# A recommendation tower on one core: transposing x on VectorE instead of TensorE, with other replica rows, stores and start-up order

## The chip, the cores and the metric

The kernel runs on one core of one Trainium2 chip. The metric is the device time of one execution in microseconds (us), taken as the median of several runs.

## The reference

For 1024 samples, 32 fields of 32 numbers each are gathered from 32 tables. The result x (1024 samples, 32 fields, 32 dims) goes through two layers of a compressed interaction network and then through a small dense tower, all in float32:

```
x0 = prev = stack(tables[f][ids[:, f]])              # (1024, 32, 32)
for W in (filter_0, filter_1):                       # 32*32 x 128, 32*128 x 128
    z = einsum('bhd,bmd->bhmd', x0, prev)            # all products of field pairs
    prev = relu(einsum('bpd,pn->bnd', z, W))         # (1024, 128, 32)
    outs.append(prev)
h = concat([concat(outs).sum(-1), dense_ctx], 1)     # (1024, 272)
y = relu(relu(h @ W_top1 + b1) @ W_top2 + b2) @ W_top3
```

## The kernel before

**Tiling.** The samples come in 8 blocks of 128. A block has 32 dims. A *slot* is one dim of one block (256 slots), a *tile* is 4 dims of one block (64 tiles, 512 columns each: 4 dims x 128 samples), so a tile has four slots, called dd = 0 to 3 below.

**Layer 1, per tile.** The first filter is folded by symmetry, so that only field pairs (h, h + s) with s = 0 to 16 are needed. `place_r` (L278, ScalarE) copies x, repeated over the partitions, from `x_rep[.., 0, :]` to the PSUM bank L1_BANK. Five `z1_chunk` operations (L382, VectorE) multiply it by shifted copies of x, `x_rep[.., 1 + n, :]`; the first four hold 4 shifts x 32 fields = 128 rows, the fifth holds shift 16 three times (96 rows), of which `half_high` (L287, ScalarE) and `half_low` (L392, VectorE) make high and low float32r parts. `l1_full` (L495) and `l1_half` (L499) on TensorE multiply by the filter. `relu1` (ScalarE), `p_low` and `sum1` (VectorE) take the result out of L1_BANK as p_hi, p_lo and a running sum.

**Layer 2, per slot.** TensorE forms eight banks of products p x w1, each of three float32r matmuls (L505 to L507). Four banks go to ScalarE (`scale_bank`, 16 operations at L305, two slots ahead), whose results GpSimd adds up (`fold_products`, L213); four go to VectorE (`multiply_add`, 16 operations at L427), which starts from GpSimd's `fold`. Each of the two engines has a ring of three PSUM banks: TensorE may write bank n for VectorE once `mac` says that bank n - 3 has been used. `merge` and `sum2` finish a slot within the next one.

**How x gets its layout.** GpSimd gathers the 32 fields of a block by indirect DMA (L208), with samples on the partitions. `order_by_dim` (L265, ScalarE, once a block) rewrites `emb` as `emb_df`, dim by dim. For each tile `turn_x` (L481, TensorE) transposes 128x128 (4 dims x 32 fields) into a corner of L1_BANK, three tiles ahead, at the third bank of slot dd = 1; it must wait until `sum1` has left that bank. `take_x` (L272, ScalarE) copies it to `x_t`. `replicate` (L180), on SyncE's DMA queue, stores it to `x_dram` in DRAM by eight DMAs of 16 KB, waits for them, waits until tile t - 2 has used its `x_rep` buffer, and loads six replicas into `x_rep`, of 128 rows of 2 KB (the sixth of 96). Each load is described with the copies (shifts) outermost and the fields inside:

```
sp.dma_start(x_rep[0:copies * FIELDS, t % 2, n, :],
             bass.AP(x_dram, first * row + t * COLS, [[step, copies], [row, FIELDS], [1, COLS]]))
```

**Order of the work.** Every engine's order is written out by hand as a loop over the slots g. VectorE does `p_low` and `sum1` of tile t + 1 in dd = 1 (at q = 2 and q = 5 of its 16 multiply-adds), the five `z1_chunk` of tile t + 2 in dd = 2 (at q = 1, 3, 6, 9, 12) and `half_low` at q = 5 of dd = 3. ScalarE does `relu1` in dd = 0, `take_x` and `place_r` in dd = 1 after its third and fourth bank, `half_high` in dd = 2 after its fourth. TensorE does L1 matmuls in dd = 3 and dd = 0, and `turn_sum2` (L527), once a block, behind `turn_x`. At the start VectorE adds the two halves of the first filter (L368), makes its low part (L370), the low part of the second filter (L374) and those of the context (L377, L379), then begins with the z1 chunks; the first 32 gathers run on GpSimd meanwhile, and 32 more (block 1) follow two to a slot in slots 0 to 15.

Of the kernel before, what the change touches and what calls it, by code (L numbers as in the profile page):

```python
# [12 lines left out]
P = 128  # L13
FIELDS = 32
# [22 lines left out]
HALF = FIELDS // 2  # L37
Z1_OPS = SHIFTS + 1
# [10 lines left out]
def build_dlrm(nc, ctx_t, ids, tables, w_top1, b_top1, w_top2, b_top2, w_top3, filt0, filt0_t, filt1, ident, out):  # L49
    es = ExitStack()  # L50
    with es:
# [6 lines left out]

        x_dram = nc.dram_tensor("x_by_field", (2 * FIELDS, TILES * COLS), F32)
# [39 lines left out]
        xt_ps = ps[:, L1_BANK, 0:P]  # L99
        s2_ps = ps[:, L1_BANK, P:2 * P]  # L100
# [14 lines left out]
        emb_by_dim = sem("emb_by_dim")  # L115
        x_turned = sem("x_turned")
        x_taken = sem("x_taken")
# [30 lines left out]
        STORES = 2 * D_TILE  # L148
        REPS = SHIFTS + 2

# [7 lines left out]

        block = es.enter_context(nc.Block())

        @block.sync
        def _(sp):
# [3 lines left out]
            sp.dma_start(w0_in[:, 1, :, :], filt0_t).then_inc(w0_loaded, 16)  # L166
            sp.dma_start(w1_raw, filt1).then_inc(w1_loaded, 16)
# [12 lines left out]
            def replicate(t):  # L180
# [10 lines left out]
                row = TILES * COLS  # L191
                for n in range(REPS):
                    first = 0 if n == 0 else S_CHUNK * (n - 1)
                    copies = S_CHUNK if n <= SHIFTS else 3
                    step = row if 0 < n <= SHIFTS else 0
                    sp.dma_start(x_rep[0:copies * FIELDS, t % 2, n, :],  # L196
                                 bass.AP(x_dram, first * row + t * COLS,
                                         [[step, copies], [row, FIELDS], [1, COLS]])).then_inc(rep_in[t % 2], 16)

            for t in range(TILES):  # L200
                replicate(t)
# [54 lines left out]
        def _(act):  # L256
# [3 lines left out]
            nc.scalar.activation(w0_lhh[:], w0_in[0:96, 0, SHIFTS, :], ACT.Copy).then_inc(w0_hi_ready, 1)  # L260
# [4 lines left out]
            def order_by_dim(k):  # L265
                act.wait_ge(gathered[k % 3], 16 * FIELDS * (k // 3 + 1))
                if k >= 2:
                    act.wait_ge(x_turned, T_BLOCK * (k - 1))
                nc.scalar.activation(emb_df[:, k % 2, :, :], emb[:, k % 3, :, :].rearrange("p f d -> p d f"),  # L269
                                     ACT.Copy).then_inc(emb_by_dim, 1)  # L270

            def take_x(t):  # L272
                act.wait_ge(x_turned, t + 1)
                if t >= 2:
                    act.wait_ge(x_stored, 16 * STORES * (t - 1))
                nc.scalar.activation(x_t[:, t % 2, :], xt_ps, ACT.Copy).then_inc(x_taken, 1)
# [37 lines left out]
            order_by_dim(0)  # L314
            for t in range(3):
                take_x(t)
# [46 lines left out]
        def _(dve):  # L363
            nc.vector.memset(ctx_in[:], 0.0).then_inc(ctx_clear, 1)
            nc.vector.memset(wc_in[:], 0.0).then_inc(ctx_clear, 1)
            dve.wait_ge(w0_loaded, 32)
# [3 lines left out]
            nc.vector.tensor_tensor(w0_lhh[0:32, :], w0_sum[0:32, SHIFTS, :], w0_lhh[0:32, :].bitcast(F32),  # L370
                                    ALU.subtract).then_inc(w0_lo_ready, 1)
# [9 lines left out]

            def z1_chunk(t, n):  # L382
# [5 lines left out]
                rows = slice(0, P if n < SHIFTS else 96)  # L388
# [238 lines left out]
```

## Time and profile before

| what | value |
|---|---|
| time, median of 3 runs | 1876.88 us (1875.71 to 1877.93) |
| the profiled execution's own time | 1877.48 us |
| its span, first to last instruction | 1875.7 us |
| mean granted TensorE clock | 0.995 |
| TensorE (PE) busy | 1736.5 us, 93% |
| VectorE (DVE) busy | 1535.6 us, 82% |
| GpSimd (POOL) busy | 1399.2 us, 75% |
| ScalarE (ACT) busy | 1285.4 us, 69% |
| share of PE in the chain that ended last | 81%, VectorE 10% |

Times in the timelines count from the start of the span. The duration printed for a matmul includes its way through the array, so that matmuls overlap in print: in a run of them the next starts 0.23 us after the one before (512 columns, float32r). Operations of VectorE and ScalarE overlap in print by about 0.09 us in the same way. "x4" after a row means that so many instructions of one form have been merged. What stands in brackets is the engine's idle time before the row and the work that ended it.

### The profile page before, as it was taken

How to read it: one execution, taken by the hardware profiler on the slowest of the kernel's cores; microseconds unless marked ns; L12 is line 12 of the kernel's file. 1: busy time of each engine (PE TensorE's matmuls, PEld its weight loads, DVE VectorE, ACT ScalarE, POOL GpSimd, SP SyncE). 2: the span in 40 equal slices, each digit the busy share in tenths (PEclk: the TensorE clock that was granted, in tenths of full speed). 3: DMA queues.
4: the chain of work that ended last, by engine and by line, in shares of the span. 5: the costliest groups of instructions: out<-in, count | busy, mean ns of one | idle time of the engine just before them, and what ended most of it. 6: DMA issues, size and time to landing. Idle time of an engine off the chain costs nothing.

```text
span 1875.7 us, 27920 instructions
## 1 busy us (share of the span) xinstructions
PE 1736.5 (93%) x6872; PEld 1268.9 (68%) x6872; DVE 1535.6 (82%) x5127; ACT 1285.4 (69%) x4387; POOL 1399.2 (75%) x1044
## 2 busy tenths in 40 slices
PE   0389999999999999999999999999999999999998
PEld 0167777777777777777777777777777777777773
DVE  1169888888988898898888888888988898888881
ACT  1167777777777777677777777777777777777772
POOL 7079978777887887787788778877877876666670
PEclk9989999999999999999999999999999999999999
DMA  3222122122212221221221122222221211111100
GB/s 103 72 70 63 59 70 65 58 65 70 57 61 68 67 61 60 70 60 61 66 71 54 61 70 67 59 62 71 60 60 66 70 55 58 68 60 59 60 1 0
DMA packets 85190, 115.19 MB, mean 61 GB/s; under 512 B 16065, under 2 KB 37185, under 8 KB 84898
## 3 DMA queue, kind: packets, MB, share of 16 engines
q1 hardware_dynamic: 76834, 109.20, 16.7%
q0 software_dynamic: 8192, 4.21, 2.9%
q8 instruction: 54, 0.88, 0.2%
q14 instruction: 110, 0.90, 0.1%
HBM read 104.96 MB, written 8.39 MB: 60 GB/s over the span
## 4 chain that ended last, share of the span: by engine, by line
PE 81%; DVE 10%; issue 3%; POOL 2%; DMA 1%; SPq 1%; ACT 0%; DVEq 0%; POOLq 0%
PE ps L505 23%; PE ps L507 22%; PE ps L506 21%; PE ps L495 12%; DVE acc L427 7%; POOL emb L209 2%; DVE sum_wide L411 2%; PE ps L488 1%; PE ps L499 1%; DMA x_rep<-x_by_field 1%; PE ps L579 1%; DVE sum_rows L446 1%; SPq L196 1%; DMA x_by_field<-x_t 0%; SPq L186 0%
## 5 line engine op out<-in xcount | busy, mean ns | idle before, releaser
L305 ACT ACTIVATE scaled<-ps,emb 128x128 f32<-128x128 f32 x4096 | 1144.2, 373 | 289.3 <-PE ps L507 285.5
L427 DVE SCALAR_TENSOR_TENSOR acc<-ps,emb,acc 128x128 f32<-128x128 f32 x3328 | 954.9, 345 | 173.1 <-PE ps L507 170.5
L505 PE MATMUL ps<-w_lo,p_hi 128*128 128x512 f32 x2048 | 923.2, 451 | 10.5 <-ACT scaled L305 7.1
L216 POOL TENSOR_TENSOR scaled<-scaled 128x1024 f32<-128x1024 f32 x256 | 614.6, 2401 | 343.5 <-ACT scaled L305 342.4
L507 PE MATMUL ps<-w_hi,p_lo 128*128 128x512 f32 x2048 | 802.2, 392 | 0.0
L506 PE MATMUL ps<-w_hi,p_hi 128*128 128x512 f32 x2048 | 801.7, 391 | 0.0
L505 PEld LDWEIGHTS ps<-w_lo,p_hi 128*128 128x128 f32 x2048 | 386.8, 189 | 195.0 <-issue 62.5
L506 PEld LDWEIGHTS ps<-w_hi,p_hi 128*128 128x128 f32 x2048 | 385.6, 188 | 123.5 <-issue 60.5
L507 PEld LDWEIGHTS ps<-w_hi,p_lo 128*128 128x128 f32 x2048 | 384.6, 188 | 84.6
L219 POOL TENSOR_TENSOR scaled<-scaled 128x512 f32<-128x512 f32 x256 | 331.4, 1295 | 20.1
L209 POOL DMA_INDIRECT emb<-table,ids_sb x256 | 254.3, 993 | 48.7 <-issue 19.2
L495 PE MATMUL ps<-z,w_in 128*128 128x512 f32 x512 | 265.6, 602 | 26.1 <-DVE z L389 26.1
L389 DVE TENSOR_TENSOR z<-ps,x_rep 128x512 f32<-128x512 f32 (+1 forms) x320 | 217.7, 682 | 60.3 <-ACT ps L285 60.3
L224 POOL TENSOR_TENSOR fold<-scaled 128x256 f32<-128x256 f32 x256 | 189.5, 740 | 20.1
L427 DVE SCALAR_TENSOR_TENSOR acc<-ps,emb,fold 128x128 f32<-128x128 f32 x512 | 155.3, 345 | 43.8 <-PE ps L507 39.8
L291 ACT ACTIVATE half_hl<-z 96x512 fp32r<-96x512 f32 x64 | 40.5, 633 | 151.2 <-DVE z L389 151.2
L495 PEld LDWEIGHTS ps<-z,w_in 128*128 128x128 f32 x512 | 98.3, 192 | 51.6 <-issue 30.5
L488 PE MATMUL ps<-eye,emb_df 128*128 128x128 f32 x64 | 19.7, 308 | 93.9 <-ACT emb_df L269 50.5
L427 DVE SCALAR_TENSOR_TENSOR ps<-ps,emb,acc 128x128 f32<-128x128 f32 x256 | 89.6, 350 | 0.0
L488 PEld LDWEIGHTS ps<-eye,emb_df 128*128 128x128 f32 x64 | 9.0, 141 | 118.4 <-issue 117.1
L433 DVE TENSOR_TENSOR ps<-ps,acc 128x128 f32<-128x128 f32 x256 | 74.0, 289 | 0.0
L446 DVE SCALAR_TENSOR_TENSOR sum_rows<-ps,sum_rows 128x128 f32<-128x128 f32 x248 | 70.0, 282 | 0.0
(45 smaller groups left out, 391.3 us busy)
## 6 DMA issues: line engine op xcount, KB each, us to landing
x_rep<-x_by_field SPq DMA_DIRECT2D x320, 256.0 KB
x_rep<-x_by_field SPq DMA_DIRECT2D x64, 192.0 KB
x_by_field<-x_t SPq DMA_DIRECT2D x512, 16.0 KB
emb<-table,ids_sb POOLq DMA_INDIRECT x256, 4.9
scaled<-filt SPq DMA_DIRECT2D x1, 2048.0 KB, 10.0
t_w<-w_top SPq DMA_DIRECT2D x2, 512.0 KB, 10.2
w_in<-filt SPq DMA_DIRECT2D x1, 320.0 KB, 3.3
w_in<-filt_t SPq DMA_DIRECT2D x1, 320.0 KB, 3.6
```

What stands on the lines that cost most here:

```text
L209: nc.gpsimd.indirect_dma_start(emb[:, k % 3, f, :], None, tables[f], bass.IndirectOffsetOnAxis(ids_sb[:, k, f:f + 1].bitcast(U32), 0)).the ...
L216: nc.gpsimd.tensor_tensor(scaled[:, s, 0:8, :], scaled[:, s, 0:8, :], scaled[:, s, 8:16, :], ALU.add).then_inc(halved, 1)
L219: nc.gpsimd.tensor_tensor(scaled[:, s, 0:4, :], scaled[:, s, 0:4, :], scaled[:, s, 4:8, :], ALU.add).then_inc(halved, 1)
L224: nc.gpsimd.tensor_tensor(fold[:, s, :, :], scaled[:, s, 0:2, :], scaled[:, s, 2:4, :], ALU.add).then_inc(folded, 1)
L305: one = nc.scalar.activation(scaled[:, g % 3, H_BANK * c + j, :], ps[:, A_AT + n % A_RING, j * N2:(j + 1) * N2], ACT.Copy, scale=field_sca ...
L389: nc.vector.tensor_tensor(z1[rows, n, :], ps[rows, L1_BANK, :], x_rep[rows, t % 2, 1 + n, :], ALU.mult).then_inc(z1_ready, 1)
L427: nc.vector.scalar_tensor_tensor(to, ps[:, D_AT + n % D_RING, j * N2:(j + 1) * N2], field_scalar(g, H_BANK * (A_BANKS + c) + j), before, A ...
L446: nc.vector.scalar_tensor_tensor(rows, chains_end(g), 0.0, rows, ALU.max, ALU.add).then_inc(summed, 1)
L495: nc.tensor.matmul(ps[:, L1_BANK, :], w0_in[:, 0, n, :], z1[:, n, :], start=(n == 0), stop=False)
L505: nc.tensor.matmul(to, p_hi[:, t % 2, cols], w1_lo[:, c, :], start=True, stop=False)
L506: nc.tensor.matmul(to, p_hi[:, t % 2, cols], w1_hi[:, c, :], start=False, stop=False)
L507: return nc.tensor.matmul(to, p_lo[:, t % 2, cols], w1_hi[:, c, :], start=False, stop=True)
```

## The change

x is transposed by VectorE in 32x32 squares: `turn_x` now issues four `transpose` operations a block, each of 8 dims x 32 fields (128x256), straight from `emb` into `x_t` (partition = 32 x group of samples + field), in block k - 1 at q = 10 of the slots (tile 4, dd 1), (4, 3), (5, 0) and (5, 1). `order_by_dim`, `take_x`, TensorE's `turn_x` and the semaphores between them are gone. A tile is stored by two DMAs of 64 KB, with the four groups of samples outermost in DRAM; columns in `x_dram` are now in the order (group, dim, sample), and `z1_chunk` puts them back into (dim, group, sample) with its output pattern. The rows of a replica are ordered (field, shift): the DRAM pattern has the 32 fields outermost. All six replicas have 128 rows; the filter's arrays are laid out anew, with an extra chunk (0.38 MB instead of 0.32 MB each) and a mask for the low part. The first tile's replicas are issued half on SyncE's and half on ScalarE's queue. The four transposes of block 0 stand before the low part of the second filter (L374) on VectorE. `place_r` comes one bank later (dd = 2, after the first bank), `half_high` too (dd = 3, after the first), `turn_sum2` goes to dd = 2, and the z1 chunks to q = 2, 5, 8, 11, 13.

```diff
@@ SyncE @@
+            sp.dma_start(mask[:], mask0).then_inc(w0_loaded, 16)
...
+        def replicate(queue, t, n):
+            first = 0 if n == 0 else S_CHUNK * (n - 1)
+            step = ROW if 0 < n <= SHIFTS else 0
+            queue.dma_start(x_rep[:, t % 2, n, :],
+                            bass.AP(x_dram, first * ROW + t * COLS, [[ROW, FIELDS], [step, S_CHUNK], [1, COLS]])
+                            ).then_inc(rep_in[t % 2], 16)
...
-                sp.wait_ge(x_taken, t + 1)
+                sp.wait_ge(x_turned, TURNS * k + TURNS * d // DIM + 1)
                 for copy in range(2):
-                    for d in range(D_TILE):
-                        at = t * COLS + d * P
-                        sp.dma_start(x_dram[copy * FIELDS:(copy + 1) * FIELDS, at:at + P],
-                                     x_t[d * FIELDS:(d + 1) * FIELDS, t % 2, :]).then_inc(x_stored, 16)
+                    sp.dma_start(bass.AP(x_dram, copy * FIELDS * ROW + t * COLS, [[P, GROUPS], [ROW, FIELDS], [1, P]]),
+                                 x_t[:, k % 2, d:d + D_TILE, :].rearrange("p d r -> p (d r)")).then_inc(x_stored, 16)
...
+            for t in range(TILES):
+                store_x(t)
                 sp.wait_ge(x_stored, 16 * STORES * (t + 1))
                 if t >= 2:
                     sp.wait_ge(z1_ready, Z1_OPS * (t - 1))
+                for n in range(REPS // 2 if t == 0 else REPS):
+                    replicate(sp, t, n)
@@ ScalarE @@
-            order_by_dim(0)
-            for t in range(3):
-                take_x(t)
+            act.wait_ge(x_stored, 16 * STORES)
+            for n in range(REPS // 2, REPS):
+                replicate(act, 0, n)
             place_r(0)
...
-                    if dd == 1 and c == 2:
-                        if t + 3 < TILES:
-                            take_x(t + 3)
+                    if dd == 2 and c == 0:
                         if t % T_BLOCK == 0 and t:
                             take_sum2(block_of(t) - 1)
-                    if dd == 1 and c == 3 and t + 2 < TILES:
-                        place_r(t + 2)
-                    if dd == 2 and c == 3 and t + 2 < TILES:
+                        if t + 2 < TILES:
+                            place_r(t + 2)
+                    if dd == 3 and c == 0 and t + 2 < TILES:
                         half_high(t + 2)
-                if dd == 3 and t % T_BLOCK == T_BLOCK - 4 and t + 4 < TILES:
-                    order_by_dim(block_of(t + 4))
@@ VectorE @@
+            def turn_x(k, n):
+                d = slice(n * DIM // TURNS, (n + 1) * DIM // TURNS)
+                dve.wait_ge(gathered[k % 3], 16 * FIELDS * (k // 3 + 1))
+                if k >= 2:
+                    dve.wait_ge(x_stored, 16 * STORES * T_BLOCK * (k - 1))
+                nc.vector.transpose(x_t[:, k % 2, d, :],
+                                    emb[:, k % 3, :, d].rearrange("p f d -> p d f")).then_inc(x_turned, 1)
+
+            for n in range(TURNS):
+                turn_x(0, n)
             dve.wait_ge(w1_hi_ready, 1)
...
-                nc.vector.tensor_tensor(z1[rows, n, :], ps[rows, L1_BANK, :], x_rep[rows, t % 2, 1 + n, :],
+                nc.vector.tensor_tensor(z1[:, n, :].rearrange("p (d g r) -> p g d r", d=D_TILE, g=GROUPS),
+                                        by_group(ps[:, L1_BANK, :]), by_group(x_rep[:, t % 2, 1 + n, :]),
                                         ALU.mult).then_inc(z1_ready, 1)
...
+                    if q == 10 and block_of(t) + 1 < BLOCKS and (t % T_BLOCK, dd) in ((4, 1), (4, 3), (5, 0), (5, 1)):
+                        turn_x(block_of(t) + 1, ((4, 1), (4, 3), (5, 0), (5, 1)).index((t % T_BLOCK, dd)))
@@ TensorE @@
-            for t in range(3):
-                turn_x(t)
...
-                    if dd == 1 and c == 2:
-                        if t + 3 < TILES:
-                            turn_x(t + 3)
-                        if t % T_BLOCK == 0 and t:
-                            turn_sum2(block_of(t) - 1)
+                    if dd == 2 and c == 0 and t % T_BLOCK == 0 and t:
+                        turn_sum2(block_of(t) - 1)
```

## Rows read from the trace of the kernel before

**Rows 1.** Page of the profile, part 1: engine, busy us (share of span), instructions.

```profile
PE 1736.5 (93%) x6872; PEld 1268.9 (68%) x6872; DVE 1535.6 (82%) x5127; ACT 1285.4 (69%) x4387; POOL 1399.2 (75%) x1044
```

**Rows 2.** Timeline of PE in one tile: start us, length us, engine, line, operation [idle before <-releaser].

```profile
1218.37 1.02 PE L495 MATMUL ps<-z,w_in 128*128 128x512 f32 x2
...
1232.81 0.39 PE L507 MATMUL ps<-w_hi,p_lo 128*128 128x512 f32 x1
1233.90 0.30 PE L488 MATMUL ps<-eye,emb_df 128*128 128x128 f32 x1 [0.70 <-DVE sum_wide L411]
1233.95 0.48 PE L505 MATMUL ps<-w_lo,p_hi 128*128 128x512 f32 x1
...
1244.67 0.50 PE L505 MATMUL ps<-w_lo,p_hi 128*128 128x512 f32 x1
...
1245.47 1.02 PE L495 MATMUL ps<-z,w_in 128*128 128x512 f32 x2
```

**Rows 3.** Timeline of VectorE (DVE) in the same tile.

```profile
1230.51 0.61 DVE L427 SCALAR_TENSOR_TENSOR acc<-ps,emb,fold 128x128 f32<-128x128 f32 x2 [0.23 <-PE ps L507]
...
1233.07 0.68 DVE L411 SCALAR_TENSOR_TENSOR sum_wide<-ps,sum_wide 128x512 f32<-128x512 f32 x1
1233.66 1.64 DVE L427 SCALAR_TENSOR_TENSOR acc<-ps,emb,acc 128x128 f32<-128x128 f32 x6
1235.63 0.87 DVE L427 SCALAR_TENSOR_TENSOR acc<-ps,emb,acc 128x128 f32<-128x128 f32 x3 [0.33 <-PE ps L507]
...
1237.01 0.61 DVE L427 SCALAR_TENSOR_TENSOR acc<-ps,emb,fold 128x128 f32<-128x128 f32 x2 [0.25 <-PE ps L507]
...
1237.73 0.68 DVE L389 TENSOR_TENSOR z<-ps,x_rep 128x512 f32<-128x512 f32 x1
...
1244.27 0.34 DVE L427 SCALAR_TENSOR_TENSOR ps<-ps,emb,acc 128x128 f32<-128x128 f32 x1
```

**Rows 4.** Timeline of ScalarE (ACT) in the same tile.

```profile
1235.95 0.62 ACT L285 ACTIVATE ps<-x_rep 128x512 f32<-128x512 f32 x1
```

**Rows 5.** Timeline of all engines, from the start of the span.

```profile
5.99 0.89 DVE L368 TENSOR_TENSOR w_in<-w_in 128x640 f32<-128x640 f32 x1 [3.52 <-DMA w_in<-filt_t]
6.02 0.95 POOL L209 DMA_INDIRECT emb<-table,ids_sb  x1 [0.30 <-issue]
...
16.86 4.41 DVE L374 TENSOR_TENSOR w_lo<-scaled,w_hi 128x4096 fp32r<-128x4096 f32 x1
17.26 4.83 POOL L209 DMA_INDIRECT emb<-table,ids_sb  x1 [0.30 <-issue]
...
48.38 1.94 ACT L269 ACTIVATE emb_df<-emb 128x1024 f32<-128x1024 f32 x1 [30.30 <-DMA emb<-table,ids_sb]
...
51.25 3.58 SPq L186 DMA_DIRECT2D x_by_field<-x_t  x8
...
55.90 7.85 SPq L196 DMA_DIRECT2D x_rep<-x_by_field  x6
...
74.87 0.60 ACT L285 ACTIVATE ps<-x_rep 128x512 f32<-128x512 f32 x1 [18.62 <-DMA x_rep<-x_by_field]
...
87.11 0.47 PE L505 MATMUL ps<-w_lo,p_hi 128*128 128x512 f32 x1 [1.50 <-DVE p_lo L399]
...
94.96 0.60 ACT L285 ACTIVATE ps<-x_rep 128x512 f32<-128x512 f32 x1 [2.64 <-DMA x_rep<-x_by_field]
```

**Rows 6.** Windows, whole core: us; busy of PE, PEld, DVE, ACT, POOL; PEclk, DMA share, GB/s.

```profile
0.00:10.00 10.00, 0.00 (x0) 0.00 (x0) 2.29 (x3) 1.28 (x1) 5.30 (x10) 1.00 0.82 291
56.00:75.00 19.00, 0.00 (x0) 0.00 (x0) 0.00 (x0) 0.38 (x2) 0.00 (x0) 1.00 0.25 86
```

**Rows 7.** Timeline of GpSimd (POOL) in the first five tiles.

```profile
120.41 2.41 POOL L216 TENSOR_TENSOR scaled<-scaled 128x1024 f32<-128x1024 f32 x1
...
211.89 2.39 POOL L216 TENSOR_TENSOR scaled<-scaled 128x1024 f32<-128x1024 f32 x1
```

**Rows 8.** Timeline of PE at the end of a block of eight tiles.

```profile
1206.81 0.30 PE L527 MATMUL ps<-eye,sum_rows 128*128 128x128 f32 x1 [0.41 <-ACT x_t L276]
```

More of the change, by code:

```diff
@@ L37 @@
 HALF = FIELDS // 2
+GROUPS = P // 32
+TURNS = 4
 Z1_OPS = SHIFTS + 1
@@ L46, with build_dlrm @@
 D_RING, D_AT = 3, 5
-def build_dlrm(nc, ctx_t, ids, tables, w_top1, b_top1, w_top2, b_top2, w_top3, filt0, filt0_t, filt1, ident, out):
+def build_dlrm(nc, ctx_t, ids, tables, w_top1, b_top1, w_top2, b_top2, w_top3, filt0, filt0_t, mask0, filt1, ident, out):
     es = ExitStack()
@@ L146, in build_dlrm @@
         y_out = sem("y_out")
-        STORES = 2 * D_TILE
+        STORES = 2
         REPS = SHIFTS + 2
+        ROW = TILES * COLS
         def block_of(t):
@@ L190, in replicate @@
                     sp.wait_ge(z1_ready, Z1_OPS * (t - 1))
[L191 to L201, printed above, removed]
+                for n in range(REPS // 2 if t == 0 else REPS):
+                    replicate(sp, t, n)
             sp.wait_ge(t_act, 14)
@@ L369, in _ @@
             dve.wait_ge(w0_hi_ready, 1)
-            nc.vector.tensor_tensor(w0_lhh[0:32, :], w0_sum[0:32, SHIFTS, :], w0_lhh[0:32, :].bitcast(F32),
-                                    ALU.subtract).then_inc(w0_lo_ready, 1)
+            nc.vector.scalar_tensor_tensor(w0_lhh[0:64, :], w0_lhh[0:64, :].bitcast(F32), mask[0:64, :],
+                                           w0_sum[0:64, SHIFTS + 1, :], ALU.mult, ALU.add).then_inc(w0_lo_ready, 1)
+            def turn_x(k, n):
[7 more added lines that the diff above has]
+                turn_x(0, n)
             dve.wait_ge(w1_hi_ready, 1)
@@ L380, in _, with by_group @@
                                     ALU.subtract).then_inc(ctx_lo, 1)
+            def by_group(columns):
+                return columns.rearrange("p (g d r) -> p g d r", g=GROUPS, d=D_TILE)
             def z1_chunk(t, n):
@@ L599 @@
     w = a["L0_rec_filter_0"].reshape(FIELDS, FIELDS, N1)
-    filt0 = np.zeros((P, SHIFTS + 1, N1), np.float32)
-    filt0_t = np.zeros((P, SHIFTS + 1, N1), np.float32)
-    for s in range(HALF + 1):
-        for h in range(FIELDS if s < HALF else HALF):
-            for copy in ((s % S_CHUNK,) if s < HALF else range(3)):
-                row, chunk = copy * FIELDS + h, s // S_CHUNK
-                filt0[row, chunk] = w[h, (h + s) % FIELDS]
-                if s:
-                    filt0_t[row, chunk] = w[(h + s) % FIELDS, h]
+    filt0 = np.zeros((P, SHIFTS + 2, N1), np.float32)
+    filt0_t = np.zeros((P, SHIFTS + 2, N1), np.float32)
+    mask0 = np.zeros((P, 1), np.float32)
+    for h in range(FIELDS):
+        for s in range(HALF):
+            row, chunk = S_CHUNK * h + s % S_CHUNK, s // S_CHUNK
+            filt0[row, chunk] = w[h, (h + s) % FIELDS]
+            if s:
+                filt0_t[row, chunk] = w[(h + s) % FIELDS, h]
+    for h in range(HALF):
+        low, high, last = S_CHUNK * h, S_CHUNK * h + 1, S_CHUNK * (h + HALF)
+        for row, chunk in ((low, SHIFTS), (high, SHIFTS), (last, SHIFTS), (low, SHIFTS + 1)):
+            filt0[row, chunk], filt0_t[row, chunk] = w[h, h + HALF], w[h + HALF, h]
+        mask0[low], mask0[high] = -1.0, 1.0
     filt1 = a["L0_rec_filter_1"].reshape(FIELDS, N1, N2).transpose(1, 0, 2).reshape(N1, FIELDS * N2)
@@ L623 @@
     build_dlrm(nc, d["ctx_t"], d["ids_in_dram"], [d[f"table_{f}"] for f in range(FIELDS)], d["w_top1"], d["b_top1"],
-               d["w_top2"], d["b_top2"], d["w_top3"], d["filt0"], d["filt0_t"], d["filt1"], d["ident"], out)
+               d["w_top2"], d["b_top2"], d["w_top3"], d["filt0"], d["filt0_t"], d["mask0"], d["filt1"], d["ident"], out)
     r = run_bass_kernel_spmd(nc, [arrays], core_ids=[0])
```

59 lines of the change are left out of this document (17 added, 42 removed).

## The prediction

> **What bounds the kernel now.** I read the page's busy shares first, then the chain of waits, then the timelines of one tile and of the first 120 us. TensorE is busy 93% of the span, VectorE 82%, GpSimd 75%, ScalarE 69% [rows 1]: TensorE is nearly the bound, so what counts is where it stands still. A tile lasts 27.10 us (1218.37 to 1245.47, the same matmul one tile later) [rows 2]. In it TensorE has one large stop. The matmul at 1232.81 should be followed 0.23 us later; the next product begins at 1233.95, so 0.91 us go, and the row between them is the transpose of x, held by VectorE's `sum1` (L411), which ends at 1233.75 [rows 2, 3]. A second, small stop ends at 1244.67, 0.06 us after VectorE's last multiply-add of slot dd = 2 ends at 1244.61: there TensorE waits for the ring of three banks [rows 2, 3]. VectorE in turn has hardly any idle time between 1230.51 and 1244.61, 0.33 and 0.25 us before two starts, both times because TensorE had stopped [rows 3]. So from dd = 1 to the end of dd = 2 VectorE is as near the bound as TensorE, and this decides how much of the 0.91 us comes back.
>
> The start is another stage. Nothing is multiplied for layer 2 before 87.11 us, and 18.97 us of that are six replica loads (55.90 to 74.87) [rows 5].
>
> **Steady tiles, the gain.** Removed from TensorE: 64 transposes and their waits; from ScalarE: 64 copies and 8 reorderings, which hid in its idle time (it is 69% busy) [rows 1]. Take the ring as a loop. TensorE's part, from its release at 1244.67 to VectorE's next start of dd = 1 at 1230.51 + 27.10 = 1257.61, is 12.94 us and does not change. VectorE's part of dd = 1 is 1237.01 - 1230.51 = 6.50 us, less two idle gaps, each with 0.09 of overlap that unbroken work would have (1233.75 against 1233.66): 6.50 - 0.42 - 0.34 = 5.74. Its dd = 2 takes 1244.61 - 1237.01 = 7.60, wherever in it the five z1 chunks stand. With 0.06 for the hand-over the new tile is 12.94 + 5.74 + 7.60 + 0.06 = 26.34 us, 0.76 less than now. TensorE runs 0.91 earlier but then waits about 0.7 us for VectorE's last bank of dd = 2 instead of 0.1: most of the stop is gained, the rest becomes a wait for L427. If VectorE were no limit, the gain would be the whole 0.91 and the small stop with it, some 1.04; if the moved copies delay the first chunk it would be less, say 0.4.
>
> **Where it does not count.** In the first 16 slots GpSimd issues two gathers a slot and runs without a pause: 13 slots from 120.41 to 211.89, 7.04 us each, 28.1 a tile, longer than the 27.10 of the others [rows 7]. There a faster TensorE gains nothing; whatever the start gives is carried through unchanged. The last three tiles had no transpose. That leaves tiles 5 to 60: 56 x 0.76 = 42.6 us. At seven block ends the transpose of `sum2`, which waited 0.41 us for `take_x` and then cost 0.30 [rows 8], moves into the new wait for VectorE: 7 x 0.71 = 5.0 us. Its cover is that wait; without it some 0.3 us each would return.
>
> **What VectorE gets.** Four 128x256 transposes a block. The trace has none. From below, 256 contiguous columns at the rate of L374, 4.41 us for 4096, are 0.28, with 0.06 of overhead 0.33 us; nothing excludes that price. The nearest row is the strided read of the same `emb` by ScalarE, 1.94 us for 1024 columns: 0.49, with overhead 0.55 [rows 5]. From above I take twice that, 1.1. I choose 0.6 us, near the strided row, for the pattern is the same. Those in dd = 3 and dd = 0 lie in VectorE's idle time behind TensorE; the two in dd = 1 stand in the loop above: 7 blocks x 2 x 0.6 = 8.4 us lost. Queued behind each are six multiply-adds, for which TensorE's ring waits.
>
> The z1 chunks keep 512 columns at 0.68 us [rows 3]; runs of 32 numbers in the output are taken as free, and 128 rows instead of 96 too. `place_r` now follows one bank later than its 1235.95 [rows 4]; the first chunk comes one multiply-add later and, with dd = 2 starting at about 1236.3, at 1237.3. I see half a microsecond of play. `half_high` moves behind a bank, which fills part of the time that ScalarE waits for the chunks. Both at nothing; without that play, each 0.1 us of waiting costs 6 us over 60 tiles.
>
> **The start.** Four terms.
> - Gathers. The one at 17.26 took 4.83 us instead of the 0.95 of the one at 6.02, while L374 ran from 16.86 to 21.27 on VectorE [rows 5]. L374 now comes after the gathers: 3.9 us. Against it speaks L368 at 5.99, beside which the gather at 6.02 kept its 0.95; so the bounds are 0 and 3.9, and I take 3.9, for the long one ends 0.82 us, about a gather, after L374. L374 and the context's parts, some 6.4 us, then run while stores and loads are under way (10 us): nothing, but on the path if those take under 6 us.
> - Reordering, transpose and copy, 48.38 to 51.25 = 2.87 us, become one transpose and a hand-over, 0.7: 2.2 us.
> - Stores, 51.25 to 55.90 = 4.65 us, eight of 16 KB. Now two of 64 KB whose outermost DRAM dimension is 4. I take 3.5 (two issues 0.9, 131 KB at 86 GB/s 1.5, landing 1.1): 1.1 us; between -1 and 2.
> - Replicas. In 56 to 75 us the DMA engines were busy 0.25 of the time at 86 GB/s, exactly 4 of 16 engines; in the first 10 us, with loads whose rows are partitions, 0.82 at 291 GB/s [rows 6]. The loads of `x_rep` have 4 copies outermost; with 32 fields outermost I expect all 16. 1.57 MB at 4 x 86 GB/s is 4.6 us; with issue and landing 7.0, instead of 18.97: 12.0 us. Bounds: 18.97 (no gain) and 6.
>
> The sum is 19.2 us at the first product. ScalarE then waited 2.64 us more for the second tile's replicas (94.96) [rows 5], which will be long there: 21.8 us. A drop of the clock behind that pause may lessen; I count nothing.
>
> The Trainium skill, "DMA: Bandwidth & Descriptors", on why a DMA increments its semaphore by 16, says that a transfer is split over the largest number up to 16 that divides the slowest dimension of both sides. The quarter of the engines agrees with it; by it the new loads get 16 and the new stores 4, and the sum stays as it is. The Trainium skill, in the same page under "Latency and other measured facts", speaks against this change: rows of DRAM whose pitch is a large power of two lose up to half the rate. `x_dram` has a pitch of 128 KiB; halving 344 GB/s would add 4.6 us to the first load, and the sum would be that much higher. No run before shows it.
>
> **Sum.** 21.8 + 42.6 + 5.0 - 8.4 = 61.0 us off the profiled execution's 1877.5 gives 1816.5. That execution is 0.6 above the median of 1876.9, so about 1816.
>
> **Rivals.**
> - VectorE takes back much of it: the transposes cost 1.1 us or are held up by GpSimd. One in dd = 1 falls beside L216, 2.4 us long [rows 7]; held for all of it, 14 x 2.4 = 34 us instead of 8.4: 1842. At 1.1 us each, 1823. Against: single-input operations of VectorE show no such waits here.
> - TensorE is the only bound: 1.04 a tile, 56 x 0.28 = 16 us more: 1800.
> - The change does not do what it says at the start: the loads stay at a quarter of the engines, or the strides spoil them. Without the 12.0 and 2.6 us it is 1831. In steady tiles the loads are needed only a tile later, so nothing more is lost.
> - Slower than before: the permuted output of the z1 chunks runs at a strided rate. All five stand in VectorE's loop, so x us more each costs 5x a tile, 60 tiles: it decides from 61/300 = 0.20 us. At the strided row's rate a chunk would be 1.0 instead of 0.6 us: 5 x 0.4 x 60 = 120 us, 1936. Against: whole runs of 32 numbers.
>
> **Chances.** Forecast 0.50, VectorE takes back 0.18, TensorE alone 0.13, start unchanged 0.14, slower 0.05. A difference within 0.2% (about what a measurement of this kernel can tell from none) would need two of these to cancel the gain: 0.01, out of the forecast's share. Range: the low end is TensorE alone with transposes at 0.33 us, 1796; the high end is the held transposes, 1842, with the 3.9 us of the gathers not gained, 1846. Left out are the slower case and mixtures.
>
> **What would show it.** Right: no L488; a tile of 26.3 us; TensorE's stop in dd = 1 gone and one of about 0.7 us, released by L427, in dd = 3; VectorE transposes of 0.5 to 0.7 us; DMA share of the first loads far above 0.25; first product near 68 us; no gather of 4.8 us. Wrong: z1 rows longer than 0.70 us, transposes over 1 us, VectorE waiting for `place_r`, or a tile still near 27.

## The result, and the profile after

| | before | changed |
|---|---|---|
| time, median | 1877.41 us (1875.71 to 1878.07) | 1818.38 us (1817.68 to 1819.20) |
| ratio, 95% interval | | 0.9687 (0.9674 to 0.9701) |
| the profiled execution's own time | 1877.48 us | 1818.83 us |

The changed kernel is 59.0 us faster. The profiled executions differ by 58.65 us; the two traces say where that lies.

Page of the profile after, part 1 (against [rows 1]), and below it the shares of the chain of work that ended last:

```profile
PE 1709.8 (94%) x6808; PEld 1270.7 (70%) x6808; DVE 1542.5 (85%) x5159; ACT 1272.1 (70%) x4315; POOL 1393.3 (77%) x1044
...
PE 51%; DVE 36%; issue 10%; POOL 2%; ACT 1%; DMA 1%; DVEq 0%; ACTq 0%; SPq 0%
```

TensorE has lost its 64 transposes of x, VectorE has 32 instructions more. In the chain TensorE's share fell from 81% to 51% and VectorE's rose from 10% to 36%: the time is now set by both in turn.

**Start or steady tiles?** One instruction far behind the start separates them: `relu1` of tile 6, then that of the last tile. ScalarE's timeline before, then after:

```profile
248.51 0.61 ACT L297 ACTIVATE p_hi<-ps 128x512 fp32r<-128x512 f32 x1
...
1797.74 0.61 ACT L297 ACTIVATE p_hi<-ps 128x512 fp32r<-128x512 f32 x1
```

```profile
226.77 0.62 ACT L286 ACTIVATE p_hi<-ps 128x512 fp32r<-128x512 f32 x1
...
1739.90 0.61 ACT L286 ACTIVATE p_hi<-ps 128x512 fp32r<-128x512 f32 x1
```

By tile 6 the changed kernel is 21.7 us ahead, by the last tile 57.8: 36.1 us come from the tiles between (1549.23 us before, 1513.13 after).

**A steady tile**, PE's timeline after (against [rows 2]), and VectorE's over the same stretch (against [rows 3]):

```profile
1199.24 1.02 PE L487 MATMUL ps<-z,w_in 128*128 128x512 f32 x2
...
1223.95 0.39 PE L499 MATMUL ps<-w_hi,p_lo 128*128 128x512 f32 x1
1224.86 0.50 PE L497 MATMUL ps<-w_lo,p_hi 128*128 128x512 f32 x1 [0.52 <-DVE ps L428]
...
1225.66 1.02 PE L487 MATMUL ps<-z,w_in 128*128 128x512 f32 x2
```

```profile
1211.46 0.61 DVE L428 SCALAR_TENSOR_TENSOR acc<-ps,emb,fold 128x128 f32<-128x128 f32 x2 [0.24 <-PE ps L499]
...
1217.19 0.61 DVE L428 SCALAR_TENSOR_TENSOR acc<-ps,emb,fold 128x128 f32<-128x128 f32 x2
...
1218.16 0.69 DVE L389 TENSOR_TENSOR z<-ps,x_rep 128x512 f32<-128x512 f32 x1
...
1224.43 0.37 DVE L428 SCALAR_TENSOR_TENSOR ps<-ps,emb,acc 128x128 f32<-128x128 f32 x1
```

From 1199.24 to 1225.66 are 26.42 us (26.40 in the mean of such tiles, 27.10 before). The stop in dd = 1 is gone. A new one stands behind 1223.95: the next matmul would follow 0.23 us later and follows 0.91 later, 0.06 us after VectorE's multiply-add ends at 1224.80. So 0.68 us are lost there, and between 1211.46 and 1224.80 VectorE has no idle time in brackets.

**Tiles that hold a transpose.** `relu1` of four tiles in a row, and the group of the transposes (line, engine, operation, shapes, count | busy us, mean ns | idle before):

```profile
412.25 0.62 ACT L286 ACTIVATE p_hi<-ps 128x512 fp32r<-128x512 f32 x1
...
439.22 0.62 ACT L286 ACTIVATE p_hi<-ps 128x512 fp32r<-128x512 f32 x1
...
466.17 0.61 ACT L286 ACTIVATE p_hi<-ps 128x512 fp32r<-128x512 f32 x1
...
492.54 0.61 ACT L286 ACTIVATE p_hi<-ps 128x512 fp32r<-128x512 f32 x1
```

```profile
L365 DVE STREAM_TRANSPOSE x_t<-emb 128x256 f32<-128x256 f32 x32 | 20.3, 643 | 26.7 <-DMA emb<-table,ids_sb 26.7
```

The steps are 26.97, 26.95 and 26.37 us: the two tiles with a transpose in dd = 1 cost 0.6 us more (0.54 over the other blocks, 26.94). One transpose takes 643 ns, at most 662.

**The start** (against [rows 5, 6]): timeline of all engines, then two windows (us, busy of PE, PEld, DVE, ACT, POOL, clock, DMA share, GB/s): the stores' end and the loads, and the middle of the loads.

```profile
7.22 0.96 DVE L353 TENSOR_TENSOR w_in<-w_in 128x768 f32<-128x768 f32 x1 [4.74 <-DMA mask<-mask]
7.29 1.70 POOL L212 DMA_INDIRECT emb<-table,ids_sb  x1 [0.30 <-issue]
...
45.29 2.08 DVE L365 STREAM_TRANSPOSE x_t<-emb 128x256 f32<-128x256 f32 x4 [26.72 <-DMA emb<-table,ids_sb]
45.93 1.25 SPq L195 DMA_DIRECT2D x_by_field<-x_t  x2
...
49.26 1.88 SPq L164 DMA_DIRECT2D x_rep<-x_by_field  x3
49.27 2.16 ACTq L164 DMA_DIRECT2D x_rep<-x_by_field  x3
...
56.96 0.60 ACT L274 ACTIVATE ps<-x_rep 128x512 f32<-128x512 f32 x1 [37.30 <-DMA x_rep<-x_by_field]
...
68.94 0.47 PE L497 MATMUL ps<-w_lo,p_hi 128*128 128x512 f32 x1 [1.50 <-DVE p_lo L400]
...
73.92 0.72 ACT L274 ACTIVATE ps<-x_rep 128x512 f32<-128x512 f32 x1
```

```profile
48.00:56.00 8.00, 0.00 (x0) 0.00 (x0) 5.58 (x3) 0.00 (x0) 0.00 (x0) 1.00 0.60 202
...
52.00:54.00 2.00, 0.00 (x0) 0.00 (x0) 1.61 (x2) 0.00 (x0) 0.00 (x0) 1.00 1.01 364
```

Loads: 49.26 to 56.96 = 7.70 us instead of 18.97. In the middle of the loads all 16 DMA engines are busy, at 364 GB/s. First product of layer 2 at 68.94 instead of 87.11, 18.2 us earlier. The second tile's `place_r` (73.92) waits for nothing.

### The profile page after: what moved, and what is told of

Read it like the earlier page. It is cut to its first block, busy times and chain, and to the rows that moved or that the text cites. A ratio compares the mean times of both kernels' runs of the same rounds, so it can differ in the third digit from the quotient of the medians.

```text
span 1817.0 us, 27208 instructions
## 1 busy us (share of the span) xinstructions
PE 1709.8 (94%) x6808; PEld 1270.7 (70%) x6808; DVE 1542.5 (85%) x5159; ACT 1272.1 (70%) x4315; POOL 1393.3 (77%) x1044
## 4 chain that ended last, share of the span: by engine, by line
PE 51%; DVE 36%; issue 10%; POOL 2%; ACT 1%; DMA 1%; DVEq 0%; ACTq 0%; SPq 0%
DVE acc L428 24%; PE ps L497 13%; PE ps L487 12%; PE ps L499 12%; PE ps L498 12%; DVE z L389 6%; DVE ps L428 2%; POOL emb L212 2%; DVE sum_wide L412 2%; DVE sum_rows L447 1%; DVE ps L434 1%; PE ps L491 1%; PE ps L565 1%; ACT scaled L294 1%; PE ps L559 0%
## 5 line engine op out<-in xcount | busy, mean ns | idle before, releaser
L294 ACT ACTIVATE scaled<-ps,emb 128x128 f32<-128x128 f32 x4096 | 1163.1, 372 | 339.1 <-PE ps L499 337.1
L497 PE MATMUL ps<-w_lo,p_hi 128*128 128x512 f32 x2048 | 913.3, 446 | 40.7 <-DVE ps L428 32.1
L212 POOL DMA_INDIRECT emb<-table,ids_sb x256 | 246.7, 964 | 48.9 <-issue 20.7
L389 DVE TENSOR_TENSOR z<-ps,x_rep 128x512 f32<-128x512 f32 x320 | 219.6, 688 | 9.8 <-ACT ps L274 9.6
L280 ACT ACTIVATE half_hl<-z 128x512 fp32r<-128x512 f32 x64 | 40.3, 630 | 109.7 <-DVE z L389 109.7
L274 ACT ACTIVATE ps<-x_rep 128x512 f32<-128x512 f32 x64 | 39.6, 619 | 38.4 <-DMA x_rep<-x_by_field 37.3
L395 DVE TENSOR_TENSOR half_hl<-z,half_hl 64x512 fp32r<-64x512 f32 x64 | 51.6, 806 | 3.3 <-ACT half_hl L280 1.4
```

What stands on the lines that cost most here:

```text
L212: nc.gpsimd.indirect_dma_start(emb[:, k % 3, f, :], None, tables[f], bass.IndirectOffsetOnAxis(ids_sb[:, k, f:f + 1].bitcast(U32), 0)).the ...
L294: one = nc.scalar.activation(scaled[:, g % 3, H_BANK * c + j, :], ps[:, A_AT + n % A_RING, j * N2:(j + 1) * N2], ACT.Copy, scale=field_sca ...
L389: nc.vector.tensor_tensor(z1[:, n, :].rearrange("p (d g r) -> p g d r", d=D_TILE, g=GROUPS), by_group(ps[:, L1_BANK, :]), by_group(x_rep[: ...
L497: nc.tensor.matmul(to, p_hi[:, t % 2, cols], w1_lo[:, c, :], start=True, stop=False)
```

## The experiments

Each kernel is the changed one with one edit, except the first, which is the kernel before with one edit. Experiment 10 joins three of the edits. Ratios are to the kernel before, on the same chip, with 95% intervals. Differences from the changed kernel (1818.38 us) are partly between chips, on which the kernel before took 1876.67 to 1877.72 us, so they are good to about 1 us.

**1. Is it VectorE's transpose, or where the wait stood?** The kernel before, with TensorE still transposing, but one bank behind the slot dd = 1, and `place_r`, `half_high` and the chunks where the change has them (the first condition stands twice: for `take_x` on ScalarE and `turn_x` on TensorE):

```diff
-                    if dd == 1 and c == 2:
+                    if dd == 2 and c == 0:
...
-                    if dd == 1 and c == 3 and t + 2 < TILES:
-                    if dd == 2 and c == 3 and t + 2 < TILES:
+                    if dd == 3 and c == 0 and t + 2 < TILES:
...
-                        if dd == 2 and q in (1, 3, 6, 9, 12):
+                        if dd == 2 and q in (2, 5, 8, 11, 13):
```

> The kernel before, with TensorE still transposing x, but each transpose, its copy and the placing of R one and a half banks later (dd = 2, behind the first bank), half_high and the z1 chunks where the changed kernel has them. Start unchanged. Theory (the loop through VectorE from dd = 1 to the end of dd = 2 is the bound; what cost time was where TensorE's transpose waited for sum1, not that TensorE did it): the transpose fits into the 0.7 us that TensorE has to spare before VectorE's last bank of dd = 2, a tile falls from 27.10 to 26.4 us, no tile is longer for transposes on VectorE, total 1877 - 56 x 0.7 - 3 = about 1835. Rival (TensorE's own work is the bound, so the transposes must leave it): a tile stays above 26.7 us and the total above 1850.

Measured: 1839.73 us, ratio 0.9801 (0.9784 to 0.9817), against 1876.67 for the kernel before. PE's timeline:

```profile
1193.88 1.02 PE L495 MATMUL ps<-z,w_in 128*128 128x512 f32 x2
...
1211.04 0.39 PE L507 MATMUL ps<-w_hi,p_lo 128*128 128x512 f32 x1
1211.27 0.27 PE L488 MATMUL ps<-eye,emb_df 128*128 128x128 f32 x1
1211.29 0.48 PE L505 MATMUL ps<-w_lo,p_hi 128*128 128x512 f32 x1
1211.61 0.40 PE L506 MATMUL ps<-w_hi,p_hi 128*128 128x512 f32 x1
...
1218.65 0.39 PE L507 MATMUL ps<-w_hi,p_lo 128*128 128x512 f32 x1
1219.51 0.50 PE L505 MATMUL ps<-w_lo,p_hi 128*128 128x512 f32 x1 [0.46 <-DVE ps L427]
...
1220.31 1.02 PE L495 MATMUL ps<-z,w_in 128*128 128x512 f32 x2
```

The tile is 26.43 us with the transpose on TensorE. Where it waits for nothing the transpose costs 0.11 us: without it L506 would start at 1211.04 + 2 x 0.23 = 1211.50, and it starts at 1211.61. The stop at the end of dd = 2 is there too (1218.65 to 1219.51). From `relu1` of tile 6 to that of the last tile this kernel takes 1513.15 us (247.30 to 1760.45), the changed one 1513.13. So 36.9 of the 59 us come from placing the transpose behind `sum1`, whichever engine does it; moving it to VectorE is worth nothing in the steady tiles taken together: what it saves at the block ends, which still last 27.17 us here, it loses in the tiles that hold a transpose. The total is 4.7 us above the expected 1835, mostly by those block ends.

**2. The transposes in other slots.**

```diff
-                    if q == 10 and block_of(t) + 1 < BLOCKS and (t % T_BLOCK, dd) in ((4, 1), (4, 3), (5, 0), (5, 1)):
+                    if q == 10 and block_of(t) + 1 < BLOCKS and (t % T_BLOCK, dd) in ((4, 3), (5, 0), (5, 3), (6, 0)):
```

> The changed kernel with the four transposes of a block in slots (4,3), (5,0), (5,3) and (6,0), none in dd = 1. Theory: the two in dd = 1 stood in VectorE's loop (tiles of 26.94 us instead of 26.40 there, 14 of them), the other slots have idle time of VectorE; total lower by 14 x 0.54 = 7.6 us, about 1811, and no tile of 26.9. Rival (a transpose costs its 0.65 us wherever it stands, or it is the transfers behind it that lengthen the tile): no difference, 1818.

Measured: 1810.18 us, 0.9645 (0.9629 to 0.9661), 8.2 less than with the change as it was made. `relu1` of the same stretch stands at 410.09, 436.47, 463.12 and 489.45: steps of 26.38, 26.65 and 26.33; from 590 to 730, 800 to 960 and 1010 to 1170 us no tile lasts over 26.42, where the changed kernel has two of 26.9 in each. Apart from the one step of 26.65, a transpose in dd = 3 or dd = 0 lies in VectorE's idle time; one in dd = 1 lies on the path.

**3. The fifth z1 chunk behind the critical bank.** If TensorE's new stop is the wait for VectorE's last bank of dd = 2, one chunk less in front of it should shrink it.

```diff
-                        if dd == 2 and q in (2, 5, 8, 11, 13):
-                            z1_chunk(t + 2, (2, 5, 8, 11, 13).index(q))
-                        if dd == 3 and q == 5:
+                        if dd == 2 and q in (2, 5, 8, 11):
+                            z1_chunk(t + 2, (2, 5, 8, 11).index(q))
+                        if dd == 3 and q == 0:
+                            z1_chunk(t + 2, SHIFTS)
+                        if dd == 3 and q == 7:
                             half_low(t + 2)
```

ScalarE's `half_high` comes one bank later with it.

> The changed kernel with the fifth z1 chunk moved out of dd = 2 to behind the first multiply-add of dd = 3, half_high one bank and half_low two multiply-adds later. Theory (VectorE's loop is the bound): its part of the loop is 0.60 us shorter, TensorE's stop at the third bank of dd = 3 (0.68 us) shrinks to about 0.1, a tile falls from 26.40 to 25.8 us, total about 1818 - 59 x 0.6 = 1783. Rival (TensorE is the bound and its stop only mirrors it, or the moved chunk stops TensorE's first L1 matmul instead): within 5 us of 1818.

Measured: 1794.61 us, 0.9558 (0.9542 to 0.9573): 23.8 us gained where 35 were expected. The direction holds, the size does not. The steady tile is 26.00 us, not 25.8. PE's timeline, and VectorE's:

```profile
1207.56 0.39 PE L501 MATMUL ps<-w_hi,p_lo 128*128 128x512 f32 x1
1207.87 0.50 PE L499 MATMUL ps<-w_lo,p_hi 128*128 128x512 f32 x1
...
1208.43 0.40 PE L501 MATMUL ps<-w_hi,p_lo 128*128 128x512 f32 x1
1208.81 1.10 PE L489 MATMUL ps<-z,w_in 128*128 128x512 f32 x2
```

```profile
1207.98 0.68 DVE L389 TENSOR_TENSOR z<-ps,x_rep 128x512 f32<-128x512 f32 x1
```

Of the stop of 0.68 us 0.08 are left (0.31 from 1207.56 to 1207.87, less 0.23). Another 0.15 appear at the next step: the first matmul of layer 1 overwrites the bank that the late chunk still reads, so it starts at 1208.81, 0.15 after the chunk ends at 1208.66 and 0.38 after the matmul before it. That second stop is what the expectation missed; its rival had named it, as the whole effect. A stop also costs the matmul behind it 0.1 us (from 1207.87 the next one starts 0.33 later, at 1208.20, instead of 0.23), and while any stop is left this stays. So 0.68 + 0.10 = 0.78 us of stops became 0.08 + 0.15 + 0.10 = 0.33, which is the measured gain to within 0.05. TensorE's own work has not been reached: 26.00 lies below the 27.10 - 1.04 = 26.06 that the prediction took for TensorE as the only bound, and 26.42 - 0.78 leaves some 25.6 us for work without stops, an estimate.

**4. A quarter of the DMA engines on purpose.** If it is the outermost dimension that decides, four outermost should bring the slow loads back.

```diff
-  [[ROW, FIELDS], [step, S_CHUNK], [1, COLS]]
+  [[8 * ROW, 4], [ROW, 8], [step, S_CHUNK], [1, COLS]]
```

> The changed kernel with the same replica loads, byte for byte in the same order of rows, but the DRAM pattern written with an outermost dimension of 4 (4 x 8 fields) instead of 32. Theory (the outermost dimension sets how many of the 16 DMA engines a transfer is split over): DMA share 0.25 during the first loads, they take about 19 us instead of 7.7, first product about 80 us instead of 68.9, the second tile waits again, total about 1833. Rival (what helped was the order of the rows, neighbours reading the same 2 KB): first product within 1 us of 68.9 and 1818.

Measured: 1817.58 us, 0.9682 (0.9666 to 0.9698), a DMA share of 0.63 in 48 to 56 us and the first product at 67.89. Nothing changed. The two new dimensions have strides that join into one of 32; that they are joined before the transfer is split would explain it, and is only argued. The run says nothing for or against the theory, and two others took its place.

**5. 31 fields instead of 32.** The first tile's loads are split into 31 fields and one, all other tiles as they are (the waits count twice as many arrivals).

```diff
+            parts = ((0, 31), (31, 1)) if t == 0 else ((0, FIELDS),)
+            for f, fields in parts:
+                queue.dma_start(x_rep[S_CHUNK * f:S_CHUNK * (f + fields), t % 2, n, :],
+                                bass.AP(x_dram, (first + f) * ROW + t * COLS, [[ROW, fields], [step, S_CHUNK], [1, COLS]])
```

> The changed kernel with each of the first tile's six loads issued as two, fields 0 to 30 and field 31: the same 2 KB rows in the same order, but 31, a prime number, as outermost dimension. Other tiles unchanged. (The edit of e4, 4 x 8 fields, joins into one run of 32 with one stride, and its transfers showed no difference.) Theory (the number of engines is a divisor, at most 16, of the outermost dimension): the large parts run on one engine, DMA share near 0.06 to 0.1 in the stretch behind 50 us, 1.5 MB at about 21.5 GB/s is some 70 us, first product near 130, total 1870 to 1885. Rival (the order of the rows is what counts, neighbours reading the same 2 KB): a few more issues, first product within 3 us of 68.9, total under 1822.

Measured: 1873.76 us, 0.9983 (0.9974 to 0.9993). One window within the loads:

```profile
50.00:60.00 10.00, 0.00 (x0) 0.00 (x0) 2.85 (x3) 0.00 (x0) 0.00 (x0) 1.00 0.06 21
```

The same bytes, less one field in 32 of each load, come at 21 GB/s (28 in 60 to 110 us) with a DMA share of 1/16; loads from 48.51 to 113.05, first product at 124.54. This one edit undoes nearly the whole gain.

**6. The old order of the rows.** The changed kernel with (shift, field) rows, the copies outermost, a sixth replica of 96 rows and the old filter arrays:

```diff
-  x_rep[:, t % 2, n, :]                [[ROW, FIELDS], [step, S_CHUNK], [1, COLS]]
+  x_rep[0:copies * FIELDS, t % 2, n, :]  [[step, copies], [ROW, FIELDS], [1, COLS]]
```

> The changed kernel with the replica rows back in the order (shift, field), copies outermost in DRAM, and the filter's arrays, the three copies of shift 16 and the halves of 96 rows as in the kernel before; all else as changed. Theory: DMA share 0.25 in the first loads, which take about 19 us instead of 7.7; first product near 80 us, and the second tile waits for its loads again, 2 to 3 us; steady tiles unchanged at 26.40 us, since a load has a whole tile's time; total 1818 + 11 + 3 = 1832. Rival (the transfers' length matters in the steady tiles too): tiles above 26.5 us, or the rows themselves make the z1 chunks slower or faster.

Measured: 1830.61 us, 0.9751 (0.9735 to 0.9768), 12.2 us slower than the changed kernel. Loads 48.65 to 67.83 = 19.2 us. Its window:

```profile
56.00:68.00 12.00, 0.00 (x0) 0.00 (x0) 0.00 (x0) 0.17 (x1) 0.00 (x0) 1.00 0.25 94
```

The first product comes at 78.67, 9.7 us later, and the second tile's `place_r` waits 3.60 us for its loads, so that at `relu1` of tile 6 (241.22) this kernel is 14.5 us behind. In the tiles from there to the last it takes 1509.86 us, 3.3 less than the changed kernel (the other kernels with its order of work took 1511.7 to 1513.3): a regular tile is 26.33 us here. So the new order of the rows is worth some 14 us at the start and gives back 2 to 3 us in the tiles, 12 us in all.

**7. The first loads on one queue.** All six on SyncE's:

```diff
-                for n in range(REPS // 2 if t == 0 else REPS):
+                for n in range(REPS):
```

> The changed kernel with all six loads of the first tile issued on SyncE's queue. Theory (16 engines are nearly busy during these loads, the queue that issues them matters by its issue times alone): six issues of 0.63 us instead of three, the last is issued 1.9 us later, the loads land 0 to 1.5 us later, total 1818 to 1820. Rival (the second queue is what brought the loads down from 19 to 7.7 us): several us later, above 1823.

Measured: 1817.87 us, 0.9680 (0.9667 to 0.9693). Loads 49.41 to 57.51 = 8.1 us, 0.4 more; in the whole time no difference can be seen. Of the parts that were tried alone, the second queue is the one without a measurable worth.

**8. The low parts first.** The low part of the second filter and the context's ahead of the transposes, as before:

```diff
-            for n in range(TURNS):
-                turn_x(0, n)
             dve.wait_ge(w1_hi_ready, 1)
...
+            for n in range(TURNS):
+                turn_x(0, n)
```

> The changed kernel with the second filter's and the context's low parts ahead of the first transposes on VectorE, where the kernel before had them. Theory (a two-input operation of VectorE that is under way when a gather begins holds the gather until it ends): one gather of about 4.8 us beside the 4.4 us operation, the first transpose and the first product 3.9 us later (72.8 instead of 68.9), total 1822. Rival (the long gather of the kernel before came from the loads of the weights on the DMA engines): all gathers 0.94 us there, first product at 68.9, 1818.

Measured: 1823.01 us, 0.9709 (0.9696 to 0.9722), 4.6 us slower. The timeline shows the long gather again:

```profile
20.38 4.41 DVE L370 TENSOR_TENSOR w_lo<-scaled,w_hi 128x4096 fp32r<-128x4096 f32 x1
...
21.14 4.47 POOL L212 DMA_INDIRECT emb<-table,ids_sb  x1 [0.30 <-issue]
```

The transposes start at 48.09, 2.8 us later than with the change. The first product (71.02) came 2.1 us later in the profiled execution, whose time was the lowest of this kernel, 1820.71.

**9. Gathers of block 1 earlier.** 24 of them before the first slot, the other eight one to a slot:

```diff
+            for f in range(24):
+                gather(1, f)
...
-                    for f in (2 * g, 2 * g + 1):
-                        gather(1, f)
+                    if g < 8:
+                        gather(1, 24 + g)
```

> The changed kernel with 24 of block 1's 32 gathers issued right behind block 0's, while GpSimd waits for the first products (44 to 74 us), and the other 8 one to a slot in slots 0 to 7. Theory (in the first 16 slots GpSimd with two gathers a slot is the bound, 28.2 us a tile): tiles 2 to 4 fall from 27.0, 28.2 and 28.2 to 26.4 us, about 4 us off the total, 1814. Rival (the first tiles are long for another reason, such as the drop of the clock or the stores and loads of the start): tiles of 28.2 us and 1818.

Measured: 1814.58 us, 0.9661 (0.9647 to 0.9676), 3.8 us less. ScalarE's `relu1` of the first tiles, in the changed kernel and here:

```profile
143.51 0.62 ACT L286 ACTIVATE p_hi<-ps 128x512 fp32r<-128x512 f32 x1
...
171.68 0.62 ACT L286 ACTIVATE p_hi<-ps 128x512 fp32r<-128x512 f32 x1
...
199.87 0.62 ACT L286 ACTIVATE p_hi<-ps 128x512 fp32r<-128x512 f32 x1
```

```profile
142.00 0.62 ACT L288 ACTIVATE p_hi<-ps 128x512 fp32r<-128x512 f32 x1
...
168.42 0.62 ACT L288 ACTIVATE p_hi<-ps 128x512 fp32r<-128x512 f32 x1
...
194.84 0.62 ACT L288 ACTIVATE p_hi<-ps 128x512 fp32r<-128x512 f32 x1
```

For the same tiles (3, 4 and 5), 28.17 and 28.19 us a tile become 26.42 and 26.42: GpSimd bounded those tiles.

**10. Experiments 2, 3 and 9 together.**

> The changed kernel with the transposes of x in slots without a load on VectorE's loop, the fifth z1 chunk in dd = 3, and 24 of block 1's gathers in the pause at the start, together. Measured alone, the first gave 8 us and the second 23 to 24. Theory (with the chunk moved TensorE is nearly the bound, tiles of 26.0 us, and 26.5 where a transpose stands in dd = 1; the gathers are a stage of their own): the effects add, 1818 - 24 - 7 - 5 = 1782. Rival (they share their gain, since TensorE's own work is reached): 1787 or more.

Measured: 1782.15 us, 0.9493 (0.9478 to 0.9507), faster than both kernels. The three gains, 8.2 + 23.8 + 3.8 = 35.8 us, add up: 36.2. A steady tile:

```profile
1103.60 0.62 ACT L288 ACTIVATE p_hi<-ps 128x512 fp32r<-128x512 f32 x1
...
1129.59 0.62 ACT L288 ACTIVATE p_hi<-ps 128x512 fp32r<-128x512 f32 x1
```

## Why the prediction was right

The forecast was 1816.0 us, 2.4 below the median; its mechanism and most of its terms hold.

**Steady tiles.** The loop through both engines gave 26.34 us; 26.40 were measured in the mean, and the stop came where it was forecast, of the forecast size (0.68 against 0.7) and with the forecast releaser. The loop went slightly low: 0.06 us on each of some 57 tiles, about 3.4 us. By the rows of the tile shown, 26.42 us long, the two parts of VectorE came out as forecast, 1217.19 - 1211.46 = 5.73 (5.74) and 1224.80 - 1217.19 = 7.61 (7.60). What was low is the part of TensorE, taken as unchanged at 12.94: from its release at 1198.44 to 1211.46 it is 13.02. Experiment 6, with the old rows, has 12.95 there in the median of its tiles, the changed kernel 13.01, so the loss goes with the new rows; through what is open.

The kernel before already held such a tile. Its last tiles have no transpose, and the last step of its `relu1`, from the row below to the one of 1797.74 above, is 26.40 us, where the step before it is 27.06:

```profile
1771.34 0.62 ACT L297 ACTIVATE p_hi<-ps 128x512 fp32r<-128x512 f32 x1
```

That VectorE's load in dd = 1 and 2 and not TensorE's limits the tile is shown by experiment 3, which took one chunk from that stretch and gained 0.40 us a tile. Experiment 1 adds what the prediction did not say: TensorE's transpose, where it does not wait, costs 0.11 us, and nothing in a loop that then waits for VectorE anyway.

**Block ends.** 5.0 us were forecast. Before, such a tile lasted 27.8 us instead of 27.1; after, 26.5 instead of 26.40. That is 7 x 0.6 = 4.2 us.

**VectorE's transposes.** 0.6 us chosen between 0.33 and 1.1: 0.643. Each of the 14 in dd = 1 costs 0.54 us of the tile, 14 x 0.54 = 7.6 us against the forecast's 8.4; experiment 2 returned 8.2 by moving them. The chunks (0.69 us against 0.68) with their permuted output cost next to nothing, as the prediction took it, which rules out the slower case; `half_low` with 64 rows costs no more than with 32 (0.81 against 0.80 us in the mean).

**The sum of the tiles** was 42.6 + 5.0 - 8.4 = 39.2 us, measured 36.1. Most of the difference is the 3.4 us of the loop. One stretch, 1342 to 1395, lost some 0.8 us more than its neighbours; the same was seen at the same tiles in experiments 2, 3 and 10. In its second tile the play of `place_r`, which the prediction put at half a microsecond, was used up, and VectorE waited:

```profile
1378.28 0.69 DVE L389 TENSOR_TENSOR z<-ps,x_rep 128x512 f32<-128x512 f32 x1 [0.32 <-ACT ps L274]
```

Why ScalarE began `place_r` late there, and what the other half is, stays open and was not tried.

**The start.** Measured 21.7 us against 21.8, but not term by term:
- Gathers: 3.9 forecast. The last landing moved from 48.38 to 45.29, 3.1 us. The gather of 4.83 us is gone, but one of 1.70 us took 0.8 us of the gain back, beside L353. Experiment 8 lost 2.8 us of it again by the order alone.
- Reordering, transpose and copy: 2.2 us forecast. 2.87 us became 45.93 - 45.29 = 0.64, a gain of 2.2.
- Stores: 3.5 us forecast, 49.26 - 45.93 = 3.33, a gain of 1.3 instead of 1.1.
- Replicas: 7.0 us forecast, 7.70; the gain is 11.3 instead of 12.0. The forecast rate of 344 GB/s was reached: 364 GB/s in 52 to 54 us, with a DMA share of 1.01; the 202 GB/s at 0.60 are for a window with issue and landing. So the middle of the loads runs at the forecast rate, and the missing 0.7 us lie towards their ends, which were not taken apart. Experiments 5 and 6 show that the outermost dimension decides: 31 gives 1/16 of the engines, 4 gives 1/4, 32 gives all of them. This agrees with the Trainium skill, "DMA: Bandwidth & Descriptors", on why a DMA increments its semaphore by 16, by which the number of engines is the largest up to 16 that divides the slowest dimension of both sides. The same page's row on pitches of a large power of two, from which the prediction took a possible halving (11.6 us), starts at 512 KiB, four times the pitch here. No halving showed at 128 KiB; the pitch itself was not varied.
- At the first product 18.2 us were gained (19.2 forecast), and the second tile's wait of 2.64 us is gone, as forecast: 20.8. Another 0.7 come behind the pause of TensorE, where the prediction counted nothing for the clock. TensorE stood still for 7.07 us before 100.39 in the kernel before, for 4.34 us before 79.51 after the change; its matmuls from there to the same later one took 6.23 and 5.56 us (windows as above, the granted clock third from the end):

```profile
100.39:106.62 6.23, 6.23 (x14) 3.64 (x15) 0.00 (x0) 3.49 (x14) 3.07 (x2) 0.61 0.29 99
```

```profile
79.51:85.07 5.56, 5.56 (x13) 3.29 (x14) 0.00 (x0) 3.53 (x14) 3.93 (x3) 0.69 0.85 284
```

In both, a part of the stretch is at the lower of the two levels, 0.50 or 1.2 GHz (100 to 105 us before, 81 to 83 after). That is 21.5 at `relu1` of tile 1, and 21.7 by tile 6. So the forecast of 21.8 was met partly by luck: 1.0 too much at the first product, 0.7 of the clock not counted.

**Where the gain did not count.** The forecast that a faster TensorE gives nothing while GpSimd gathers without a pause is right: from tile 1 to tile 5 `relu1` takes 109.7 us before (111.64 to 221.35) and 109.8 after (90.10 to 199.87), with tiles of up to 28.2 us in both; experiment 9 shows that it is the gathers.

**The rivals.** VectorE taking back much of it (1842 or 1823): none of the 32 transposes took over 0.66 us, though seven of them began while a long operation of GpSimd was running (that of 220.42 beside one of 2.39 us from 220.26), so these did not hold them. TensorE as the only bound (1800) was priced too low in its gain: it added up the stops of one tile, 1.04 us, and left out the 0.1 us that each costs the matmul behind it and a third stop of 0.08 (0.31 from 1242.73 to 1243.04, less 0.23); with these the gain would be some 1.4 us a tile. Even experiment 3 has not reached that state. The start without its gain (1831) is nearly experiment 6, 1830.61; its price for the start, 14.6 us, fits the 14.5 by tile 6, while the agreement of the totals is in part chance, since 2 to 3 us come back in the tiles.

## What to carry to other kernels

Before moving an operation to another engine because the bound engine stands still at it, ask whether it is the operation or what it waits for: here a later place in the same order gave 36.9 of 59 us. When two engines feed each other through a ring, compute the loop through both over the stretch where the second has no idle time; that gave the tile to 0.06 us, told which work had to leave the stretch, and the last version did so at 1782 us. And write a DMA's outermost dimension as a count that all sixteen engines can share.

## What was unexpected in the hardware

A two-input VectorE operation already under way held up GpSimd's indirect gather until it ended: gathers took 4.83 us (before) and 4.47 us (experiment 8) beside the 4.4 us operation, another 4.51 in experiment 10, and 1.70 beside L353's 0.96, where 0.95 is usual. In all four the gather took what was left of the operation when it began, plus 0.82 us (4.01, 3.65, 3.70 and 0.89 us were left), to 0.01 us. In experiment 10 one that began 0.14 us before the end of such an operation took its usual 0.95. The exception stands in [rows 5]: at 6.02, 0.03 us after L368 began, a gather kept its 0.95 us, while the one at 7.29, 0.07 us after L353 began, did not. The Trainium skill, "SBUF — State Buffer", under "Who interferes with whom", says that such an operation takes only the read side of the port shared with GpSimd and, as an inference, does not stop the writing of descriptors. These rows show the gather held. It also reads its indices from SBUF (`ids_sb`), so it need not be the descriptors that wait; which side of the port does it no run here can show.

Splitting one row in 32 off a transfer made it some eight times slower (64.5 us against 7.70).
